# A two-block mixer on one core: the router's sums weighted on TensorE, weights loaded before the second half of x, and x turned by DMA transposes

### What does this kernel compute?

```python
def attn(x):                       # M = 4 mixers, the 2 best of each token are used
    gate_logits = x @ gate_W
    top_vals, top_idx = top_k(gate_logits, 2); weights = softmax(top_vals)
    g, v, d = x @ Wg[m] + bg[m], x @ Wv[m] + bv[m], x @ Wd[m] + bd[m]
    h = linear_scan(sigmoid(g) * tanh(v), 0.001 + 0.998 * sigmoid(d))   # along the tokens
    return sum over m of comb[..., m] * h[m]
def ffn(x):                        # E = 8 experts, one for each sequence
    z = layernorm(x) * ln_g + ln_b
    z_bn = batchnorm(mean of z over the tokens)
    probs = softmax(z_bn @ Wr + br); idx = argmax(probs); gate = probs[idx]
    h = relu(z @ W_down[idx] + b_down[idx])
    return (h @ W_up[idx] + b_up[idx]) * gate
x = x + layernorm(attn(layernorm(x)))
x = x + layernorm(ffn(layernorm(x)))
```

### What does the change do?

1. x of sequences 1 to 7: instead of normed float32 rows that TensorE turns and ScalarE and VectorE split out of PSUM, the rows are normed in place in `x_in`, ScalarE writes the high halves as rows, VectorE the low halves (`x_rows`, which lies in the memory of `normed`), and two DMA transposes on SyncE's queue bring them into `xh` and `xl`. The layout of these becomes [feature, parity, token tile, k, token]. Sequence 0 is still turned by TensorE.
2. The router: the sums over the tokens go straight into four small matmuls against `wr_mul` (Wr times the norms' factors, computed once), the constant part is added to `br_all` once, and the expert's index is taken from the logits instead of the probabilities. The gate's reciprocal is the plain sum of the exponentials.
3. The start: the three matrices of mixer 0 are loaded before the second half of x, and TensorE turns that half after three banks.
4. The places of many pieces in the engines' orders change.

```diff
+        wr_mul = sb("wr_mul", [P, KT, E])
-        xh = sb("xh", [P, 2, KT, S], F16)
-        xl = sb("xl", [P, 2, KT, S], F16)
+        xh = sb("xh", [P, 2, T, KT, P], F16)
+        xl = sb("xl", [P, 2, T, KT, P], F16)
+        x_rows = normed[:].rearrange("p t d -> p (t d)").bitcast(F16).rearrange("p (a t d) -> p a t d", a=2, t=T)
-        MIX_LINKS, ROUTE_LINKS, STAT_LINKS, OUT_LINKS = 8, 14, 3, 1
+        MIX_LINKS, ROUTE_LINKS, STAT_LINKS, OUT_LINKS = 8, 6, 3, 1
...
             load_x_chunk(first, 0)
             load_matrix(0, GATE)
-            load_x_chunk(first, 1)
             load_matrix(0, DECAY)
             load_matrix(0, VALUE)
+            load_x_chunk(first, 1)
+            load_vecs()
+            load_gate_weights()
...
+            def move_x(nx):
+                for a, split, moved in ((0, x_split_hi, xh_moved), (1, x_split_lo, xl_moved)):
+                    sp.wait_ge(split, done(nx) - C)
+                    sp.sem_inc(split_seen, 1)
+                    sp.dma_start_transpose(out=(xh, xl)[a][:, nx.par].rearrange("p t k j -> p (t k) j"),
+                                           in_=x_rows[:, a].rearrange("p t d -> p (t d)")).then_inc(moved, 16)
...
                 load_next_x(bt, nx)
                 load_resid(bt)
                 load_expert(pv)
+                move_x(nx)
                 load_weights(bt, nx)
                 store(pv)
...
             def normalise_x(nx, ts):
 
                 act.wait_ge(x_scaled, done(nx))
-                normalise("x", x_in, ts, x_normed, C if ts[-1] == T - 1 else 0)
+                normalise("x", x_in, ts, x_normed, 1, x_in)
+
+            def high_rows_x(nx, c):
+
+                act.wait_ge(x_normed, done(nx, c))
+                act.activation(x_rows[:, 0, span(c)], x_in[:, span(c)], ACT.Copy).then_inc(x_split_hi, 1)
@@ ACT, run @@
                     if i == 24:
                         normalise_x(nx, tiles(0))
+                        router_sigmoids(pv)
                     if i == 25:
-                        router_sigmoids(pv)
+                        normalise_x(nx, tiles(1))
+                        hidden_part(pv, 0)
                     if i == 27:
-                        normalise_x(nx, tiles(1))
-                    if i == 28:
-                        hidden_part(pv, 0)
+                        high_rows_x(nx, 0)
                     if i == 29:
+                        high_rows_x(nx, 1)
                         hidden_part(pv, 1)
...
-                    if i == 32:
-                        high_x(nx, 0)
-                    if i == 35:
-                        high_x(nx, 1)
...
+            def low_rows_x(nx, c=None):
+                for cc in chunks(c):
+                    dve.wait_ge(x_split_hi, done(nx, cc) - C)
+                    dve.tensor_tensor(x_rows[:, 1, span(cc)], x_in[:, span(cc)], x_rows[:, 0, span(cc)],
+                                      ALU.subtract).then_inc(x_split_lo, 1)
...
-            def route_in(pv):
+            def route_logits(pv):
 
                 link = linker(route_link, ROUTE_LINKS * pv.n)
-                dve.wait_ge(uh_ready, KT * C * (pv.n + 1))
-                link(dve.tensor_tensor(z_mean[:, 0], u_sums[:, :, 0], u_sums[:, :, 1], ALU.add))
-                link(dve.tensor_tensor(z_mean[:, 1], z_mean[:, 0], route_mul[:], ALU.mult))
-                link(dve.tensor_tensor(z_mean[:, 2], z_mean[:, 1], route_add[:], ALU.add))
-                link(dve.tensor_scalar(z_wr[:, 0], wr[:, 0], z_mean[:, 2, 0:1], None, ALU.mult))
-                dve.scalar_tensor_tensor(z_wr[:, 1], wr[:, 1], z_mean[:, 2, 1:2], z_wr[:, 0], ALU.mult, ALU.add
-                                         ).then_inc(z_ready, 1)
-
-            def route_logits(pv):
-                link = linker(route_link, ROUTE_LINKS * pv.n + 4)
                 dve.wait_ge(route_done, pv.n + 1)
                 link(dve.tensor_tensor(r8[:, 3], ps_route, br_all[:], ALU.add))
                 link(dve.tensor_reduce(r1[:, 0:1], r8[:, 3], AX.X, ALU.max))
                 dve.tensor_scalar(r8[:, 0], r8[:, 3], r1[:, 0:1], None, ALU.subtract).then_inc(delta_ready, 1)
+                link(dve.scalar_tensor_tensor(r8[:, 7], r8[:, 3], r1[:, 0:1], order8[:], ALU.is_equal, ALU.mult))
+                dve.tensor_reduce(r1[:, 4:5], r8[:, 7], AX.X, ALU.max).then_inc(index_ready, 1)
+                dve.wait_ge(index_ready, 2 * pv.n + 1)
+                dve.tensor_scalar(index[:], r1[:, 4:5], -1.0, float(E), ALU.mult, ALU.add).then_inc(index_ready, 1)
@@ route_pick @@
                 link(dve.tensor_reduce(r1[:, 1:2], r8[:, 5], AX.X, ALU.add))
-                link(dve.reciprocal(r1[:, 2:3], r1[:, 1:2]))
-                link(dve.tensor_scalar(r8[:, 6], r8[:, 5], r1[:, 2:3], None, ALU.mult))
-                link(dve.tensor_reduce(r1[:, 3:4], r8[:, 6], AX.X, ALU.max))
-                link(dve.scalar_tensor_tensor(r8[:, 7], r8[:, 6], r1[:, 3:4], order8[:], ALU.is_equal, ALU.mult))
-                dve.tensor_reduce(r1[:, 4:5], r8[:, 7], AX.X, ALU.max).then_inc(index_ready, 1)
-                dve.wait_ge(index_ready, 2 * pv.n + 1)
-                dve.tensor_scalar(index[:], r1[:, 4:5], -1.0, float(E), ALU.mult, ALU.add).then_inc(index_ready, 1)
-
-                link(dve.reciprocal(r1[:, 5:6], r1[:, 3:4]))
-                dve.scalar_tensor_tensor(r1[:, 6:7], r1[:, 5:6], EPS * D * (H_SCALE * W_SCALE) ** 2, r1[:, 5:6],
+                dve.scalar_tensor_tensor(r1[:, 6:7], r1[:, 1:2], EPS * D * (H_SCALE * W_SCALE) ** 2, r1[:, 1:2],
                                          ALU.mult, ALU.mult)
@@ VectorE, before run_first @@
             x_moments(first, 0)
-            low_matrix(0, GATE)
             scale_x(first, 0)
             normalise("x", x_in, x_scaled, x_normed, first, 0)
+            low_matrix(0, GATE)
+            low_matrix(0, DECAY)
+            low_x(first, 0)
             x_moments(first, 1)
-            low_x(first, 0)
             scale_x(first, 1)
+            low_gate_weights()
+            low_matrix(0, VALUE)
             normalise("x", x_in, x_scaled, x_normed, first, 1)
...
+            copy_vecs()
             low_x(first, 1)
@@ VectorE, run @@
                 scan(bt, pcs[2])
+                scale_x(nx)
                 weigh(bt, pcs[2])
-                route_in(pv)
                 route_logits(pv)
-                route_pick(pv)
                 low_u(pv)
                 multiply(bt, pcs[3])
                 scan(bt, pcs[3])
+                route_pick(pv)
                 weigh(bt, pcs[3])
+                low_rows_x(nx)
                 join_h(pv, 0)
                 join_h(pv, 1)
...
-                low_x(nx)
                 low_h(pv)
@@ VectorE, the tail of last @@
                 t_moments(bt, 1)
-                low_u(bt, 0)
                 scale_t(bt, 1)
                 normalise("t", t_rows(bt), t_scaled, u_ready, bt, 1)
+                low_u(bt, 0)
+                route_logits(bt)
+                low_u(bt, 1)
+                route_pick(bt)
                 finish_late(pv, None)
-                route_in(bt)
-                route_logits(bt)
-                route_pick(bt)
-                low_u(bt, 1)
                 join_h(bt, 0)
                 low_h(bt, 0)
                 join_h(bt, 1)
                 low_h(bt, 1)
                 y_moments(bt, 0)
+                scale_y(bt, 0)
                 y_moments(bt, 1)
-                scale_y(bt, 0)
@@ TensorE @@
-                                        v[:, bt.par, k, chunk(c)], start=(n == 0), stop=(n == 3 * KT - 1))
+                                        v[:, bt.par, span(c), k], start=(n == 0), stop=(n == 3 * KT - 1))
...
             def route(pv):
 
-                pe.wait_ge(z_ready, pv.n + 1)
-                pe.matmul(ps_route, ones[:], z_wr[:, 1], start=True, stop=True).then_inc(route_done, 1)
+                pe.wait_ge(wr_ready, KT)
+                pe.wait_ge(uh_ready, KT * C * (pv.n + 1))
+                for k in range(KT):
+                    for c in range(C):
+                        ins = pe.matmul(ps_route, u_sums[:, k, c:c + 1].broadcast_to([P, P]), wr_mul[:, k],
+                                        start=(k == 0 and c == 0), stop=(k == KT - 1 and c == C - 1))
+                ins.then_inc(route_done, 1)
@@ TensorE, run_first @@
-                    if i == 0:
+                    if i == 1:
                         turn_vecs()
+                    if i == 3:
                         turn_x(bt, 1)
-                    if i == 1:
+                    if i == 4:
                         first_gates(bt)
...
-                    if i == 28:
-                        turn_x(nx)
-                    if i == 35:
+                    if i == 38:
                         pe.wait_ge(experts_ready, 6)
                         gates(nx)
@@ TensorE, run @@
                     if i == 25:
                         route(pv)
-                    if i == 31:
+                    if i == 28:
                         down(pv)
```

(146 more changed lines are left out.)

65 lines of the change are left out of this document (31 added, 34 removed).

### What does the profiler show before the change?

How to read it: one execution, slowest core, us unless ns; L and a number is a source line. 1 busy time by engine, 2 the same in 40 slices (tenths; PEclk the granted TensorE clock), 3 DMA queues, 4 the chain that set the end, 5 groups by cost and what they waited for, 6 DMA issues and landing times. The chain is left out here.

```text
span 722.4 us, 11016 instructions
## 1 busy us (share of the span) xinstructions
PE 646.8 (90%) x3577; PEld 343.6 (48%) x3577; DVE 601.1 (83%) x1177; ACT 460.5 (64%) x803; POOL 60.6 (8%) x67
## 2 busy tenths in 40 slices
PE   3799999999998999999998999999998999898623
PEld 2345464445643554444644555445644564444411
DVE  7588977889789987889789988898789987889876
ACT  3565736876477665976477765976478765756403
POOL 2010001100010000200010000200010001001101
PEclk9899999999999999999999999999999999999955
DMA  8550106000800035000710026000620024000012
GB/s 219 134 174 1 59 21 215 0 12 2 286 7 11 1 123 175 0 12 1 242 51 11 1 91 205 1 12 1 220 72 12 1 75 161 10 2 1 0 54 73
DMA packets 40615, 49.71 MB, mean 69 GB/s; under 512 B 6470, under 2 KB 36458, under 8 KB 40554
## 3 DMA queue, kind: packets, MB, share of 16 engines
q1 hardware_dynamic: 40556, 48.96, 21.6%
HBM read 38.85 MB, written 8.52 MB: 66 GB/s over the span
## 5 line engine op out<-in xcount | busy, mean ns | idle before, releaser
L1256 PE MATMUL ps_main<-xh,w_hi 128*128 128x512 f16 x768 | 294.7, 384 | 8.9 <-ACT decay_s L514 4.8
L1256 PE MATMUL ps_main<-xh,w_lo 128*128 128x512 f16 x768 | 294.2, 383 | 0.0
L1256 PE MATMUL ps_main<-xl,w_hi 128*128 128x512 f16 x768 | 293.7, 382 | 0.0
L811 DVE TENSOR_TENSOR_SCAN hid<-decay_s,hid 128x1024 f32<-128x1024 f32 (+1 forms) x64 | 138.1, 2158 | 7.7 <-DVE hid L829 1.4
L514 ACT ACTIVATE hid<-ps_main,vecs 128x512 f32<-128x512 f32 x128 | 88.2, 689 | 85.5 <-PE ps_main L1256 85.0
L514 ACT ACTIVATE decay_s<-ps_main,vecs 128x512 f32<-128x512 f32 x128 | 88.1, 689 | 61.1 <-PE ps_main L1256 60.2
L1256 PEld LDWEIGHTS ps_main<-xh,w_hi 128*128 128x128 f16 x768 | 76.4, 100 | 101.3 <-ACT decay_s L514 11.4
L1256 PEld LDWEIGHTS ps_main<-xl,w_hi 128*128 128x128 f16 x768 | 75.8, 99 | 92.9 <-issue 4.1
L1256 PEld LDWEIGHTS ps_main<-xh,w_lo 128*128 128x128 f16 x768 | 75.8, 99 | 84.4 <-issue 2.8
L514 ACT ACTIVATE gate_s<-ps_main,vecs 128x512 f32<-128x512 f32 x128 | 87.8, 686 | 32.4 <-PE ps_main L1256 31.5
L829 DVE TENSOR_TENSOR hid<-gate_s,hid 128x1024 f32<-128x1024 f32 (+1 forms) x72 | 79.3, 1101 | 8.1 <-ACT hid L514 6.7
(11 more groups left out here) (139 smaller groups left out, 567.5 us busy)
## 6 DMA issues: line engine op xcount, KB each, us to landing
comb_all<-comb_dram SPq DMA_DIRECT2D x32, 512.0 KB, 4.9
x_in<-in_L_attn_x SPq DMA_DIRECT2D x16, 512.0 KB, 7.2
resid<-in_L_attn_x SPq DMA_DIRECT2D x8, 1024.0 KB, 6.2
out<-resid SPq DMA_DIRECT2D x7, 1024.0 KB, 5.6
expert<-experts SPq DMA_DIRECT2D x8, 192.5 KB, 2.1
w_stage<-in_L_attn_Wg SPq DMA_DIRECT2D x4, 256.0 KB, 3.3
w_stage<-in_L_attn_Wd SPq DMA_DIRECT2D x4, 256.0 KB, 4.5
w_stage<-in_L_attn_Wv SPq DMA_DIRECT2D x4, 256.0 KB, 5.1
```

Source lines behind the costliest of these rows:

```text
L811: dve.tensor_tensor_scan(states(pc), staged(decay_s, pc, pc.c), states(pc), start, ALU.mult, ALU.add).then_inc(scanned, 1)
L1256: ins = pe.matmul(ps_main[:, i % BANKS], w[:, 3 * m + kind, k, half * P:(half + 1) * P], v[:, bt.par, k, chunk(c)], start=(n == 0), stop=( ...
```

### What were the times without the change?

| what | value |
|---|---|
| median of 3 timed runs | 723.6 us (722.87 to 725.25) |
| the profiled execution's own time | 724.18 us |
| its span | 722.4 us |
| TensorE matmul (PE) busy | 646.8 us (90%) |
| VectorE (DVE) busy | 601.1 us (83%) |
| ScalarE (ACT) busy | 460.5 us (64%) |
| mean granted TensorE clock | 0.961 |

### What happened to the run time?

Run time went down by 3.8%.

The changed kernel takes 695.87 us (median of 9 runs, 693.8 to 701.13) against 723.68 us (10 runs): the ratio is 0.9623, with a 95% interval of 0.9596 to 0.965, about 27 us less. The span of this kernel's profile is 698.9 us. The profiled execution took 700.67 us, 4.8 us over that median, so the two traces differ by only 23.5 us of span.

What follows compares the result with a forecast made beforehand. TensorE was taken to set the pace in the middle turns, with VectorE keeping up. Gains of 19 (six turns) + 2 (sequence 0) - 2 (new waits) + 3 (start) + 5 (tail) = 27 us gave 697 us, range 687 to 712 us.

Steps and rivals of the forecast that it cites:

- TensorE's time comes off the end: Middle turns: TensorE, busy 81.8 of 85 us, sets the pace; what leaves it shortens the kernel if VectorE keeps up.
- The balance of 3.2 us a turn: Middle turns: TensorE's removed transposes and router wait, less the added small matmuls; about 3.2 us each, 19 us over six.
- 2 us in all for new waits: Small new TensorE waits before the expert's matmuls, which come three banks earlier, take back 2 us.
- The router: Middle turns: most of TensorE's 1.74 us wait goes; four small matmuls replace one of 0.39 us, perhaps 0.5 us more.
- The DMA transposes: Middle turns: TensorE loses 16 transposes of x, 1.96 us plus 0.28 us of waiting; two 512 KB transfers have some 18 us.
- The strongest way to the other side: Transfers take 15 us each, TensorE waits about 12 us in seven turns: about 780 us; chance of slower 0.14.
- 2 us in sequence 0: Sequence 0: TensorE no longer turns the next x, which saves 2 us.
- The start: First bank, at 16.29 us after waiting for x's second half, should start some 3 us sooner.
- The tail: End of the kernel: a shorter chain, a shorter path to the index and earlier scaling bring about 5 us.
- u_split's 1.20 us: Tail: this piece leaves the chain that ends last, saving its 1.20 us.
- the path from the sums to the index: Tail: the 4.7 us from z_mean to the expert's index shrink by about 3 us.
- the earlier scaling of the first half: Tail: scaling the first half earlier gives about 1 us.

Runs made afterwards that it cites:

- the first experiments: Follow-up runs, number not told; listed first: 16 extra transposes a middle turn in the changed kernel, 705.23 us; the short router alone in the kernel before, 710.23 us.

### Why was the prediction right?

Predicted were 697 us; the kernel takes 695.9. The main cause of the gain is that TensorE, which sets most of the pace in the middle turns, lost two things there: the wait for the router's input, and the transposes of x. The mean turn went from 82.29 to 78.76 us. With the short router alone in the old kernel it took 710.2 us, 14 us less; with 16 transposes put back on TensorE in each middle turn, the changed kernel took 705.2 us, by the ratios 8 us more. The total fits better than its parts: the router brought more than it was given, the transposes and the tail less.

**TensorE's time comes off the end.** Right, but not in full. The prediction counted every microsecond that left TensorE. Of 11.5 us put back, 8.0 arrived. The rest went into waits that TensorE has in every second turn of the changed kernel: two of 0.87 and 0.79 us there, 0.57 and 0.25 with the work put back. They stand before banks of the mixers; the prediction looked for new waits only before the expert's matmuls. The balance of 3.2 us a turn, less 2 us in all for new waits, gave 17 us in six turns. Measured are 3.5 us a turn, or 3.0 without the two slow turns of the profile before (81.8 to 78.8 us), which is 18 us in six: the total of the turns is right.

**The router.** Of the right kind and too small. Four matmuls take 0.95 us instead of 0.39, as forecast; a wait of 1.74 to 2.09 us in each turn is gone; 1.5 us a turn were measured with the router alone. The balance of 3.2 us a turn, less 2.24 for the transposes (1.96 of work and 0.28 of waiting), leaves 1 us a turn for the router, 6 us in six turns, and some 3 us in the tail; alone it brought 14 us. The 1.5 us a turn make 9 of them and the end 1.3. The rest is open: that run's trace was 1.7 us ahead before the first middle turn's wait, and its granted clock fell at none of the middle turns, while two turns of the kernel before were 2.4 us longer together than their like.

**The DMA transposes.** The strongest way to the other side, transfers of 15 us each, did not come: they land in 4.5 and 4.9 us. TensorE without its own transposes was given 2.24 us in each of six turns and 2 us in sequence 0, 15 us, less 2 us for new waits; DMA transposes alone, with the old router and start, brought 2 and 6 us in two forms. What the prediction did not see is that the gain hangs on ScalarE's order. With the transposes alone, and ScalarE's copies of the high halves behind its wait for the expert, the kernel took 721.8 us, nearly as before: TensorE lost 2.2 us of work and waiting a turn and found 2.4 us of new waits for two PSUM banks (1.84 and 0.57 us). With these copies one bank earlier, it took 718.0 us, and an undisturbed turn 80.5 us instead of 81.3; the two times by themselves are not clear of noise. In the changed kernel the copies are split over banks 27 and 29, between evacuations, and the expert's matmuls come at bank 28.

**The start.** The earlier first bank was given 3 us. It started 3.35 us earlier (12.94 against 16.29 us), and the start alone brought 3.3 us (719.9 us, ratio 0.9955, interval 0.9921 to 0.9989). The number is right; that it is the earlier bank is not shown, since that run's granted clock was higher too in the first 100 us (0.99 and 0.97 in two stretches, against 0.93 and 0.96).

**The tail.** Wrong: it was given 5 us and brought 1.6 (from the last plane's weighing to the end 41.7 us before, 40.1 after). Three steps failed. First, u_split's 1.20 us, VectorE's low halves of u, stood in the chain only because VectorE was filling the time of GpSimd's power; without it the chain runs through that power, 1.02 us. Second, the path from the sums to the index shrank by 1.5 us, not 3: the four matmuls took 1.86 us there instead of 0.95, the granted clock being at half (1.2 GHz), against 0.61 us for the one before. Third, the earlier scaling of the first half put GpSimd's second power, 1.02 us, into the chain, which the moments of the other half had hidden; from the first of y's moments to the end it is 12.4 us before and 12.5 after.

**The sum.** The parts alone brought 2.0% (router), 0.45% (start) and 0.85% (DMA transposes with the copies in a good place), together 3.3%, and the whole change 3.8%. The rest, some 3 us, is smaller than the uncertainty of the four ratios together (some 5 us), so it may be noise; if not, it belongs to the new places or to the parts acting together, and no run separated that. That the prediction hit within 2 us is in part luck: a tail that was 3.4 us too good, and TensorE's work and waits for the transposes, counted as 13 us in six turns less 2 for new waits where 11.5 us put back were worth 8, stood against a router that alone brought 14 us instead of 9. The direction doesn't rest on that luck: the middle turns by themselves gave 18 us.

### What carries over to other kernels?

Work taken off the pacing engine is worth its time only as far as the engine that empties its buffers is ready: look at what that engine does in the banks around the place, and put new work where it stands idle, rather than between a wait and an evacuation. Before you remove an instruction from a tail, look at what ran beside it: if another engine's operation was hidden under it, you gain only the difference. A stall seen in one profile, above all one that hangs on a transfer's landing, may belong to that execution; ten timed runs of the part alone did not bear out what two traces had suggested.

### What did the hardware show that I had not expected?

The clock can fall after a wait much shorter than a turn. In the four traces in which TensorE stood 1.73 to 2.09 us before the router's matmul in the six middle turns (the kernel before, the new start alone, the DMA transposes alone in both forms), the granted clock fell right behind that matmul in 7 of 24 cases, to the half level for a few microseconds (a mean of 0.59 over the 4 us from 140 us in the kernel before). Six of these turns can be set against one of their like, in the same trace, without a fall, and they were 0.6 to 1.8 us longer. In the four traces without the full wait (the changed kernel, the one with extra transposes, the router alone, the filled wait), with 24 more middle turns, it fell in none. The kernel with the wait filled by useless matmuls has only six of these turns, and none in six would come about by chance one time in eight at that rate; that filling alone keeps the clock up is likely, but not shown. The last turn is a second case: in all eight traces TensorE waits 1.97 us there for ScalarE's normed rows, and in six of them, the changed kernel's among them (0.64 over the 4 us from 596 us), the clock fell behind it. The Trainium skill ("TensorE: Matmul & The Clock Gate", section "What's actually happening") says that the gate follows how busy TensorE has been, and knows a full and a half rate; by that rule, the trace agrees, though here the same wait led to a fall only sometimes.

The executions' times go with that clock: in 18 executions of the kernel before, timed beside the first experiments, the fastest (716.95 us) had a mean granted clock of 0.974 and the slowest (726.55 us) 0.959, and in between the one mostly falls as the other rises. The four runs with the router alone lay within 2 us.
